# First layer's sums of squares on ScalarE, block by block, in two half-sweeps of a four-layer graph network

### What does this kernel compute?

```python
h = relu(layernorm(x)); x = x + L0(h, adj)      # hyperbolic layer, "ball"
h = relu(layernorm(x)); x = x + L1(h, adj)      # adj @ h twice, with swish
h = relu(layernorm(x)); x = x + L2(h, adj)      # adj and adj.T, with row and column sums
h = relu(layernorm(x)); x = x + L3(h, adj)      # embedding, 4 nearest nodes, last product

# the end of L0, after xt = logmap0(...):
support_t = adj @ xt
h = proj(expmap0(support_t, 1), 1)              # needs norm(support_t) of each row
xt = relu(logmap0(h, 1))                        # a row scale times relu(support_t)
return proj(expmap0(xt, 1), 1)                  # needs norm(relu(support_t)) of each row
```

### What was edited?

In the second and third half-sweeps, the two VectorE row reductions (`s_sum`, `relu_sum`) are gone. ScalarE's two squares, each one instruction of 128 x 2048, become 16 instructions of 128 x 128 each, with its accumulator's result read out after every one, in four quarters that are spread over the tiles. The norms' square root is issued one or two tiles sooner. TensorE's wait before it may overwrite PSUM is now for the last ScalarE square.

```diff
     "ball": {
-        "v": ["s_sum", "relu_sum", "s_floor", "s_inv", "s_scale", "u_norm", "u_floor", "u_inv", "u_scale",
+        "v": ["s_floor", "s_inv", "s_scale", "u_norm", "u_floor", "u_inv", "u_scale",
               "scale", "res"] + NORM_V,
...
-PSUM_READ = {"ball": ("v", "relu_sum"), "swish": ("v", "biased"),
+PSUM_READ = {"ball": ("a", "relu_sq"), "swish": ("v", "biased"),
...
-    ("ball", 0): {"a": [1, 3, 4, 5, 8, 9, 12, 12, 13, 14, 14],
-                  "v": [3, 5, 8, 8, 9, 9, 9, 10, 10, 10, 10, 10, 10],
+    ("ball", 0): {"a": [1, 1, 2, 2, 3, 3, 4, 4, 5, 5, 6, 8, 12, 12, 13, 14, 14],
+                  "v": [7, 8, 8, 9, 9, 9, 10, 10, 10, 10, 10],
                   "p": [0]},
-    ("ball", 1): {"a": [1, 3, 4, 5, 8, 9, 13, 13, 13, 15, 15],
-                  "v": [3, 5, 8, 9, 10, 10, 10, 10, 10, 10, 10, 10, 11],
+    ("ball", 1): {"a": [1, 2, 2, 3, 3, 4, 4, 5, 5, 6, 7, 9, 13, 13, 13, 15, 15],
+                  "v": [8, 9, 9, 9, 10, 10, 10, 10, 10, 10, 11],
                   "p": [1]},
...
                 if kind == "ball":
-                    yield next(when)
-                    wait(act, "p", e, "nat3")
-                    did(e, "s_sq", nc.scalar.activation(scr, acc(half), ACT.Square))
+                    yield from square_sums(e, "s_sq", by_tile(scr), nat(half), v(9), when,
+                                           lambda q: wait(act, "p", e, f"nat{q}"))
                     yield next(when)
                     did(e, "relu", nc.scalar.activation(yT, acc(half), ACT.Relu))
                     steps.own()
+                    yield from square_sums(e, "relu_sq", nat(half), by_tile(yT), v(10), when)
                     yield next(when)
-                    did(e, "relu_sq", nc.scalar.activation(acc(half), yT, ACT.Square))
-                    yield next(when)
-                    wait(act, "v", e, "relu_sum")
                     did(e, "norms", nc.scalar.activation(sm[:, 11:13, :], sm[:, 9:11, :], ACT.Sqrt))
...
-                    wait(dve, "a", e, "s_sq")
-                    did(e, "s_sum", row_sum(v(9), by_tile(scr)))
-                    yield next(when)
-                    wait(dve, "a", e, "relu_sq")
-                    did(e, "relu_sum", row_sum(v(10), nat(half)))
-                    yield next(when)
                     wait(dve, "a", e, "norms")
```

### What does the profiler show before the change?

One profiled execution on the slowest core, in us unless ns is written; L12 is line 12 of the kernel. 1 busy time (PEld: TensorE's weight loads), 2 busy tenths in 40 slices (PEclk: granted clock), 3 DMA queues, 4 the chain that ended last, 5 costly groups with the idle time before them and its releaser, 6 DMA issues.

```text
span 1691.9 us, 19257 instructions
## 1 busy us (share of the span) xinstructions
PE 1602.6 (95%) x6570; PEld 1181.5 (70%) x6570; DVE 1348.8 (80%) x1155; ACT 1131.6 (67%) x1310; POOL 297.3 (18%) x262
## 2 busy tenths in 40 slices
PE   3599998999999999999999999999998999999996
PEld 3377676778878787778778687877786667654453
DVE  6788889878888888888888888888699999971122
ACT  7778977777867878777767676776665555552232
POOL 4000000000000000000000000000115555667774
PEclk9799999999999999999999999999999999999998
DMA  5499896989889898989889896979301323239994
GB/s 191 152 375 355 302 383 221 357 315 353 326 329 357 306 384 309 372 321 374 321 320 350 295 383 248 381 286 345 148 1 31 125 81 106 84 128 338 345 322 156
DMA packets 76316, 460.00 MB, mean 272 GB/s; under 512 B 9360, under 2 KB 19024, under 8 KB 22096
## 3 DMA queue, kind: packets, MB, share of 16 engines
q1 hardware_dynamic: 72144, 450.62, 72.1%
q0 software_dynamic: 4096, 8.40, 1.6%
HBM read 454.75 MB, written 4.19 MB: 271 GB/s over the span
## 4 chain that ended last, share of the span: by engine, by line
PE 60%; DVE 15%; ACT 7%; POOL 6%; DMA 5%; issue 5%; ACTq 0%; POOLq 0%; DVEq 0%; SPq 0%
PE ps L1477 45%; POOL operand L1321 6%; DVE lo L954 6%; PE ps L1405 4%; PE ps L1376 3%; PE ps L1378 3%; PE ps L1377 3%; DMA raw<-adj_t 2%; DVE sm L1178 2%; PE ps L1338 2%; DMA raw<-adj 2%; DVE sm L1183 2%; ACT hi L709 2%; DVE res L1054 2%; PE ps L1380 1%
## 5 line engine op out<-in xcount | busy, mean ns | idle before, releaser
L954 DVE TENSOR_TENSOR lo<-raw,hi 128x2048 fp32r<-128x2048 f32 x345 | 789.2, 2291 | 142.7 <-PE ps L1477 101.7
L1477 PE MATMUL ps<-hi,split_x 128*128 128x512 f32 x2896 | 719.8, 391 | 0.0
L1477 PEld LDWEIGHTS ps<-hi,split_x 128*128 128x128 f32 x2896 | 545.2, 188 | 118.2
L709 ACT CAST hi<-raw 128x2048 fp32r<-128x2048 f32 x230 | 437.9, 1913 | 163.6 <-DMA raw<-adj_t 142.4
L1477 PE MATMUL ps<-lo,split_x 128*128 128x512 f32 x1448 | 407.0, 403 | 22.0 <-DVE lo L954 21.0
L1477 PEld LDWEIGHTS ps<-lo,split_x 128*128 128x128 f32 x1448 | 258.4, 188 | 113.6 <-issue 51.5
L706 ACT ACTIVATE hi<-raw 128x2048 fp32r<-128x2048 f32 x123 | 235.7, 1917 | 71.2 <-DMA raw<-adj 39.6
L1287 POOL TENSOR_TENSOR res<-res,bias_last 128x2048 f32<-128x2048 f32 x2 | 9.2, 4606 | 1177.7 <-DVE neg_sq L1226 1177.7
L1405 PE MATMUL ps<-raw,operand 128*128 128x512 f32 x472 | 206.8, 592 | 0.0
L1405 PEld LDWEIGHTS ps<-raw,operand 128*128 128x128 f32 x472 | 89.1, 190 | 102.6 <-issue 100.9
L1321 POOL DMA_INDIRECT operand<-rows,sm x128 | 121.8, 952 | 41.2 <-issue 37.8
(11 more groups left out here) (219 smaller groups left out, 1424.1 us busy)
## 6 DMA issues: line engine op xcount, KB each, us to landing
raw<-adj_t SPq DMA_DIRECT2D x354, 1024.0 KB, 5.3
raw<-adj SPq DMA_DIRECT2D x64, 1024.0 KB, 5.7
kept<-adj_t SPq DMA_DIRECT2D x5, 1024.0 KB, 9.2
operand<-rows,sm POOLq DMA_INDIRECT x128, 4.4
out<-res SPq DMA_DIRECT2D x8, 256.0 KB, 4.6
rows<-operand SPq DMA_DIRECT2D x7, 256.0 KB, 5.8
rows<-operand SPq DMA_DIRECT2D x1, 192.0 KB, 2.0
sq_wide<-b_ball SPq DMA_DIRECT2D x1, 64.0 KB, 3.0
```

The source lines that it names most:

```text
L709: nc.scalar.copy(hi[:, n % HI, :], tile).then_inc(hi_ready, 1)
L954: nc.vector.tensor_tensor(lo[:, n % LO, :], loaded(s, t), hi[:, n_hi % HI, :].bitcast(F32), ALU.subtract).then_inc(lo_ready, 1)
L1477: ins = nc.tensor.matmul(ps[:, 4 * half + b, :], w, tile[:, b * BANK:(b + 1) * BANK], start=(t == 0 and j == 0), stop=True, skip_group_che ...
```

### What were the times without the change?

| | before |
|---|---|
| median of 3 runs | 1697.51 us |
| profiled execution | 1693.73 us, span 1691.9 us |
| TensorE matmul busy | 1602.6 us (95%) |
| VectorE busy | 1348.8 us (80%) |
| ScalarE busy | 1131.6 us (67%) |
| mean DMA rate | 272 GB/s |
| mean granted TensorE clock | 0.986 |

### Did it help?

Run time went up by 0.53%.

The changed kernel takes 1706.39 us (median of 9 runs) beside 1699.23 us before on the same chips: ratio 1.0053, 95% interval 1.0038 to 1.0068. By the ratio it is slower by about 9 us (6.5 to 11.6); the two medians by themselves are 7.2 us apart.

What follows compares the result with a forecast made beforehand. TensorE was taken to set the pace, held in the epilogues by waits for `lo`, so by ScalarE or VectorE. 1697.5 + 5 + 3 = 1705.5 us, less a little from VectorE, gave 1705.0 us, range 1695.5 to 1712.

Steps and rivals of the forecast that it cites:

- ScalarE gains 4.3 us per epilogue: Each epilogue: two sets of 16 blocks at 0.25 us, 4.0 us a set, replace two instructions of about 1.87 us.
- TensorE about 5 us later in the first epilogue: First epilogue: ScalarE already busy 48.6 of 52 us, its spare 3.4 us mostly late, the blocks early; 5 us lost.
- 3 us more in the second, although ScalarE has 10.7 us idle there: Second epilogue: blocks push `hi` back 4.3 us at the start, where `lo` has no tile in hand; 3 us lost.
- The first quarter must also wait for the transposes: First epilogue: a further delay, with the norms now preceding one more `hi`; no size of its own, within the 5 us.
- A little given back by the relieved VectorE: Later in the kernel, VectorE, rid of 9.1 us of reductions, gives a little back: from 1705.5 to 1705 us.
- The strongest way to the other side: Epilogues: reductions ahead of `lo` caused its waits, quarters fit between copies; about 7 of 10 us go, 1690.5 us; faster (over 0.2%) 0.15.
- The total, 1705.0 us: Whole kernel: 1697.5 + 5 + 3 = 1705.5 us, less a little from VectorE; slower by over 0.2% had chance 0.65.

### Why was the prediction right on the whole, and where its sizes were off?

The main cause: ScalarE does more in the two epilogues, and the rounded copies (`hi`) of the matrix tiles queue behind it. A row-sum set took 16 blocks at 0.25 to 0.29 us, 4.0 to 4.7 us, where one square of 128 x 2048 took 1.88 us. VectorE cannot form `lo` without `hi`, nor TensorE multiply without `lo`, so TensorE's idle time ahead of its `lo` products rose from 10.5 to 18.0 us between 153 and 320 us, and the time rose by the factor 1.0053, about 9 us. With the squares put back to one instruction each and no row sums formed at all, the ratio was 0.9987 (0.9968 to 1.0005): the loss is the blocks'. Between that kernel and the changed one, which differ in how the squares are cut and summed, lie 0.0066 x 1699 = 11 us; about 2 us come back from VectorE.

- *ScalarE gains 4.3 us per epilogue.* Right in kind, too small: the pace of 0.25 us a block came from the network's entry, whose blocks read PSUM. The second set reads SBUF and writes PSUM, and its blocks came every 0.29 us. 16 x 0.25 + 16 x 0.29 - 2 x 1.88 = 4.9 us per epilogue, 9.8 us in all. The Trainium skill ("ScalarE: Activation LUTs", "What ACT_TABLE_LOAD costs") gives an instruction with immediate scale and bias 186 ns + 0.833 ns per element, and an overlap of 93 ns with the next. An estimate by it is 1892 ns for 2048 elements, where the trace has 1889 and 1870 ns. For 128 elements the estimate is 200 ns from start to start; blocks without the accumulator agreed from SBUF (0.20 us) and came faster from PSUM (0.16 us). With the accumulator it was 0.09 us more.
- *TensorE about 5 us later in the first epilogue.* By the one pair of traces 6.0 us, from one transposition to the next (101.8 to 107.8 us), of which 4.5 us are idle time of TensorE.
- *3 us more in the second, although ScalarE has 10.7 us idle there.* By the traces 5.0 us (98.1 to 103.1 us). TensorE's idle time rose by 2.5 us, close to the forecast. The other 2.5 us are longer products, for which the forecast had no term: the granted clock of this stage was 0.95 after and 0.98 before. Whether that belongs to the change stays open. Over whole executions the granted clock was 0.984 to 0.985 in the nine runs of the changed kernel and 0.983 to 0.987 in 32 later runs of the kernel before. That ScalarE's idle time does not help was right: its longest idle piece in this epilogue, 4.17 us before the change and 4.14 us after, stands ahead of the copy at 286.00 and at 295.69 us, and the last block had ended by 282.9 us.
- *The first quarter must also wait for the transposes.* It did, 3.2 us in the two epilogues (the whole squares had waited 1.6 us), but this did not matter. With each set in one piece at the old places, where the blocks waited 0.3 us, the ratio was 1.0054 (1.0030 to 1.0078), the same. The norms were back at their old tile in that kernel, so their earlier place did not matter either.
- *A little given back by the relieved VectorE.* The forecast took 0.5 us off for it, and the runs point to more. Adding both reductions again to the changed kernel took the ratio to 1.0063 (1.0046 to 1.0081), 1.7 us more. Blocks with the reductions kept were at 1.0076 (1.0050 to 1.0102), 3.7 us above the blocks at the old places without them. Whole squares without reductions were 2.2 us under the kernel before. Each difference alone is within the noise, but together they say about 2 to 4 us. None of the three intervals reaches the ratio at which all 9.1 us that VectorE had been given would count (1.0107 with the reductions, 0.9946 with the whole squares). The strongest way to the other side, in which the reductions were what held back `lo` (1690.5 us), needed about 7 us from them. VectorE's waits for `hi` rose from 8.6 to 26.1 us instead.
- *The total, 1705.0 us.* By 1697.5 x 1.0053 it is 1706.5 us. That it is so close is in part luck. The blocks were forecast at 8 us and cost about 11 us by the ratios, the relief at 0.5 us and was worth 2 us or more, and the two errors partly cancel.

How the price splits: with the blocks but no accumulator, so with no readout and no sums, the ratio was 1.0022 (1.0007 to 1.0037). Neither that kernel nor the one with whole squares (0.9987) has the reductions, so the cutting into blocks costs 0.0035 x 1699 = 5.9 us, and the readouts, up to 1.0053, 5.3 us. ScalarE's pace gives 4.0 us for the cutting and 5.8 us for the readouts, TensorE's idle time in the traces 4.1 and 2.9 us. Both parts are real, and the exact shares stay open.

### What carries over to other kernels?

Before moving work from one engine to another, ask which of the two makes what the others wait for, and at what place in its queue the new work stands: here, idle time later in the stage did not pay for it. The accumulator was cheap on wide rows and dear on narrow ones. In the kernel before, one `hi` copy of 2048 elements with a readout followed another after 1.89 us (169.08 to 170.97 us), one without after 1.80 us (295.91 to 297.71 us), so the readout added about 0.09 us to 1.8 us (the profile has the first as ACTIVATE and the second as CAST). It added the same 0.09 us to blocks of 0.16 to 0.20 us, and each block also paid the start of an instruction. So compare groups x pace with the one wide instruction plus the reduction that it replaces. The relieved engine's busy time may simply turn into waiting for the engine that was loaded. And where the profile names the releaser of a wait, look at what that releaser itself waited for: here TensorE's idle time stood against VectorE, and its cause was ScalarE.

### What did the runs show of the hardware that was not expected?

Blocks with the accumulator came every 0.25 us when they read PSUM and wrote SBUF, and every 0.29 us when they read SBUF and wrote PSUM; without it 0.16 and 0.20 us. The Trainium skill ("ScalarE: Activation LUTs", "Step-by-step: what each stage is for") says that ScalarE writes PSUM faster than SBUF. The whole squares agree by a hair (1870 ns into PSUM, 1889 ns into SBUF). For blocks the pace was the other way round here, with source and destination both exchanged, so that the source may be what tells.

Some waits of TensorE cost more after they had ended. After waits of 2.5 and 3.6 us in the changed kernel the granted clock fell. Its stretches (length, then busy time and instructions of TensorE, its weight loads, VectorE, ScalarE and GpSimd, then granted clock, DMA share, GB/s):

```profile
166.00:171.00 5.00, 2.80 (x12) 1.95 (x11) 2.83 (x2) 4.97 (x20) 0.00 (x0) 1.00 1.01 405
172.00:176.00 4.00, 4.00 (x11) 2.83 (x11) 2.29 (x1) 3.97 (x19) 0.00 (x0) 0.58 0.25 102
...
303.00:308.00 5.00, 5.00 (x12) 3.94 (x13) 3.09 (x4) 4.74 (x9) 0.00 (x0) 0.50 0.30 75
```

A clock of 0.50 is the lower of its two levels, 1.2 GHz instead of 2.4 GHz. The eight `hi` products behind the wait took 3.34 us at 172.31 us and 3.61 us at 304.84 us, where eight at full clock take 1.98 us: 1.4 and 1.6 us more. The Trainium skill ("TensorE: Matmul & The Clock Gate", "Part 1: The HAM clock gate") describes the clock as gated by how busy the engine has lately been, which these stretches agree with. Not every such wait was followed by it: one of 2.56 us in the kernel before, ahead of the product at 292.55 us, was not (the eight behind it took 1.98 us). In the kernel with the reductions added again, the same wait of 2.50 us in the same place (at 173.80 us, not 171.30) was not either: the eight behind it took 1.98 us. The kernel before had two such dips in this range, the changed one three.
